# First cosine projections inside the last feed-forward tiles, tiles 0 to 3 quantised singly, low halves on GpSimd

## The edit

Tiles 0 to 3 of the feed-forward input are normalised and quantised one at a time, at four places between softmax steps (`norm_and_quantize`), instead of as two pairs. In the feed-forward stage VectorE normalises the first four tiles of the cosine input before the last hidden tile, and TensorE turns them and projects units 0 to 3 among the turn of the last hidden tile and the last two down products; the squares and sums of units 0 and 1, and the scaling of unit 0, go ahead of the last add. The first value tile is moved to unit 4. The subtraction that forms the low half of every query and key unit goes from VectorE to GpSimd.

```diff
--- before.py
+++ after.py
@@ -857,14 +857,20 @@
         z_scaled, z_power = zq.take(NT * D), zq.take(NT * D)
         f_amax, f_inv = zq.take(NT * D // QB), zq.take(NT * D // QB)
 
-        def quantize_z(v, own, pairs):
-
-            n = 2 * D
-            quantize(v, own, [(z[:, 2 * h:2 * h + 2, :].rearrange("p k d -> p (k d)"),
-                               z_scaled[:, n * h:n * (h + 1)], z_power[:, n * h:n * (h + 1)],
-                               f_amax[:, n * h // QB:n * (h + 1) // QB], f_inv[:, n * h // QB:n * (h + 1) // QB])
-                              for h in pairs],
-                     lambda piece, last: own.bring(last, zq_ready, pairs[0] + piece + 1))
+        def quantize_z(v, own, pieces, n):
+
+            def at(tiles):
+                cols_ = slice(D * tiles[0], D * (tiles[-1] + 1))
+                blocks_ = slice(D * tiles[0] // QB, D * (tiles[-1] + 1) // QB)
+                return (z[:, tiles[0]:tiles[-1] + 1, :].rearrange("p k d -> p (k d)"), z_scaled[:, cols_],
+                        z_power[:, cols_], f_amax[:, blocks_], f_inv[:, blocks_])
+
+            quantize(v, own, [at(tiles) for tiles in pieces],
+                     lambda piece, last: own.bring(last, zq_ready, n + piece))
+
+        def quantized_at(k):
+
+            return k + 1 if k < NT // 2 else NT // 2 + (k - NT // 2) // 2 + 1
 
         def four_heads(a):
             return a.rearrange("p b (h s) -> p b h s", s=S2)
@@ -1055,17 +1061,22 @@
                 own.bring(v.tensor_tensor(xk, xk, psum[:, 7, 0:D], ALU.add), cres_done, k + 1)
                 tile_stats(v, own, xk, k, next_n)
 
+            def norm_and_quantize(k):
+                norm_x(v, own, b, next_n, next_j, tiles=(k,))
+                quantize_z(v, own, ((k,),), k + 1)
+
             soft(0)
             for k in range(NT):
                 if k + 1 < NT:
                     soft(k + 1)
                 if k >= 1:
                     add(k - 1)
+                if k == NT - 1:
+                    norm_and_quantize(2)
                 weigh(k)
                 if k in (NT - 3, NT - 2):
-                    g = k - (NT - 3)
-                    norm_x(v, own, b, next_n, next_j, tiles=(2 * g, 2 * g + 1))
-                    quantize_z(v, own, (g,))
+                    norm_and_quantize(k - (NT - 3))
+            norm_and_quantize(3)
             add(NT - 1)
 
 
@@ -1107,11 +1118,14 @@
                                      start=i == 0, stop=i == len(FK) - 1)
                 last.then_inc(down_psum, 1)
 
+            def turn_next(g):
+                transpose_z(pe, j + 1, lambda k: pe.wait_ge(z_ready, NT * (j + 1) + k + 1), pairs=(g,), first_bank=7 - g)
+
             pe.wait_ge(ffn_w_in, 16 * 3)
-            transpose_z(pe, j, lambda k: pe.wait_ge(zq_ready, k // 2 + 1), pairs=(0,), first_bank=4)
+            transpose_z(pe, j, lambda k: pe.wait_ge(zq_ready, quantized_at(k)), pairs=(0,), first_bank=4)
             pe.wait_ge(zT_ready, 4 * j + 1)
             gate_up(0)
-            transpose_z(pe, j, lambda k: pe.wait_ge(zq_ready, k // 2 + 1), pairs=(1, 2, 3), first_bank=4)
+            transpose_z(pe, j, lambda k: pe.wait_ge(zq_ready, quantized_at(k)), pairs=(1, 2, 3), first_bank=4)
             for k in range(NT):
                 if k + 1 < NT:
                     if k % 2:
@@ -1119,10 +1133,22 @@
                     gate_up(k + 1)
                 if k == 0:
                     pe.wait_ge(zT_ready, 4 * j + 2)
+                if k == NT - 1:
+                    break
                 turn(k)
                 if k >= 1:
                     down(k - 1)
+            turn_next(0)
+            down(NT - 2)
+            pe.wait_ge(zT_ready, 4 * (j + 1) + 1)
+            turn_next(1)
+            pe.wait_ge(hid_made, NT)
+            cosine_project(pe, j + 1, 0)
+            cosine_project(pe, j + 1, 1)
+            turn(NT - 1)
+            cosine_project(pe, j + 1, 2)
             down(NT - 1)
+            cosine_project(pe, j + 1, 3)
 
         def ffn_act(a, own, j):
@@ -1139,6 +1165,10 @@
                 if k + 1 < NT:
                     silu(k + 1)
                 q = k % 2
+                if k == NT - 1:
+                    for g in range(2):
+                        keep_zT(a, j + 1, pairs=(g,), first_bank=7 - g)
+                    cosine_act_step(a, 0)
                 a.wait_ge(ht_psum, k + 1)
                 if k >= 2:
...
@@ -1170,10 +1200,13 @@
             hidden(0)
             for k in range(NT):
                 if k + 1 < NT:
+                    if k + 1 == NT - 1:
+                        norm_x(v, own, b, next_n, next_j, tiles=range(NT // 2))
                     hidden(k + 1)
                 if k >= 1:
                     add(k - 1)
-            norm_x(v, own, b, next_n, next_j, tiles=range(NT // 2))
+            cosine_dve_step(v, own, 0)
+            cosine_dve_step(v, own, 1)
             add(NT - 1)
 
 
@@ -1188,21 +1221,20 @@
         x_root, x_inv = r.take(2 * NT, CH), r.take(2 * NT, CH)
         VALUES_AFTER = {3: [0], 6: [1], 9: [2], 12: [3], 15: [4], 17: [5], 18: [6], 19: [7]}
 
+        def cosine_project(pe, j, u):
+            if u >= 4:
+                pe.wait_ge(cx_scaled, u - 3)
+            if u % 4 == 0:
+                pe.wait_ge(zT_ready, 4 * j + u // 4 + 1)
+            if u == 0:
+                pe.wait_ge(cos_w_in, 16 * 2)
+            w_ = cwkv[:, :, 0:CH * CD] if u % 2 else cwq
+            for c in range(DC):
+                last = pe.matmul(psum[:, u % 4, :], zT[:, c, u // 2 * P:(u // 2 + 1) * P], w_[:, c, :],
+                                 start=c == 0, stop=c == DC - 1)
+            last.then_inc(cx_psum, 1)
+
         def cosine_pe(pe, own, j):
-            def project(u):
-
-                if u >= 4:
-                    pe.wait_ge(cx_scaled, u - 3)
-                if u % 4 == 0:
-                    pe.wait_ge(zT_ready, 4 * j + u // 4 + 1)
-                if u == 0:
-                    pe.wait_ge(cos_w_in, 16 * 2)
-                w_ = cwkv[:, :, 0:CH * CD] if u % 2 else cwq
-                for c in range(DC):
-                    last = pe.matmul(psum[:, u % 4, :], zT[:, c, u // 2 * P:(u // 2 + 1) * P], w_[:, c, :],
-                                     start=c == 0, stop=c == DC - 1)
-                last.then_inc(cx_psum, 1)
-
             def turn_parts(u):
                 pe.wait_ge(cx_split, u + 1)
...
-            for u in range(UNITS + 4):
-                if u == 2:
+            for u in range(4, UNITS + 4):
+                if u < UNITS:
+                    cosine_project(pe, j, u)
+                turn_parts(u - 4)
+                if u == 4:
                     transpose_z(pe, j, lambda k: pe.wait_ge(z_ready, NT * j + k + 1), pairs=(2, 3), first_bank=4)
-                if u < UNITS:
-                    project(u)
-                if u >= 4:
-                    turn_parts(u - 4)
+                    value_tile(0)
                 for k in VALUES_AFTER.get(u, []):
                     value_tile(k)
...
-        def cosine_act(a, own):
+        def cosine_act_step(a, u):
...
+        def cosine_act(a, j):
+            cosine_act_step(a, 1)
+            for u in range(2, UNITS + 4):
+                if u == 3:
+                    keep_zT(a, j, pairs=(2, 3), first_bank=4)
+                cosine_act_step(a, u)
             a.wait_ge(cx_split, UNITS)
+
+        def cosine_values_dve(v, own, k):
+            v.wait_ge(cv_psum, k + 1)
+            own.bring(v.tensor_copy(v_pairs[:, k, :, :, 0:CD],
+                                    psum[:, 6 + k % 2, :].rearrange("p (m o x) -> p m o x", o=2, x=CD)),
+                      cv_ready, k + 1)
+
+        def cosine_dve_step(v, own, u):
+            if u < UNITS:
+                v.wait_ge(cx_squared, u + 1)
+                v.reduce_sum(out=x_root[:, u], in_=x_square[:, u % 2], axis=AX.X).then_inc(cx_summed, 1)
+            if 1 <= u <= UNITS:
+                i = u - 1
+                v.wait_ge(cx_root, i + 1)
+                own(v.tensor_scalar(x_root[:, i], x_root[:, i], 1e-12 / QK, None, ALU.max))
+                own.wait()
+                own(v.reciprocal(x_inv[:, i], x_root[:, i]))
+                own.wait()
+                if i >= 4:
+                    v.wait_ge(cx_high, i - 3)
+                    v.wait_ge(cx_split, i - 3)
+                v.tensor_tensor(x_unit[:, i % 4], psum[:, i % 4, :].rearrange("p (h x) -> p h x", h=CH),
+                                x_inv[:, i].unsqueeze(2).to_broadcast([P, CH, CD]), ALU.mult).then_inc(cx_scaled, 1)
+            for k in VALUES_AFTER.get(u - 1, []):
+                cosine_values_dve(v, own, k)
 
...
+        def cosine_pool(g):
+            for i in range(UNITS):
+                g.wait_ge(cx_scaled, i + 1)
+                g.wait_ge(cx_high, i + 1)
+                g.tensor_tensor(x_parts[:, i % 4, :, 1], x_unit[:, i % 4], x_parts[:, i % 4, :, 0],
+                                ALU.subtract).then_inc(cx_split, 1)
+            g.wait_ge(cx_split, UNITS)
```

(39 more changed lines are left out.)

## The computation

```python
x = x + _L0_xattn_ref(_layernorm(x), ctx, mask, ...)      # 16 heads, 77 keys, softmax
x = x + _L0_ffn_ref(_layernorm(x), w_gate, w_up, w_down)
x = x + _L1_attn_ref(_layernorm(x), Wq, Wkv, Wo)

def fp4_linear(x, w):          # both are rounded in blocks of 16 to scale * {0, .5, 1, 1.5, 2, 3, 4, 6}
    return einsum("bsk,nk->bsn", fp4_quant_dequant(x), fp4_quant_dequant(w))

def _L0_ffn_ref(x, ...):
    return fp4_linear(silu(fp4_linear(x, w_gate)) * fp4_linear(x, w_up), w_down)

def _L1_attn_ref(x, ...):      # 8 heads of 64
    q, k = l2norm(x @ Wq), l2norm(k_of(x @ Wkv))
    p = exp(q @ k.T * 16 - 16)
    return (p @ v / p.sum(-1)) @ Wo
```

## Where the time went without the edit

| what | value |
|---|---|
| median of 3 runs | 3216.59 us (3211.52 to 3217.14) |
| the profiled execution's own time | 3211.83 us, span 3210.1 us |
| mean granted TensorE clock | 0.939 |
| PE / DVE / ACT / POOL busy | 2788.0 (87%) / 2388.1 (74%) / 1367.0 (43%) / 631.3 us (20%) |
| the chain that ended last | PE 54%, DVE 33%, issue 5%, ACT 4%, DMA 2%, POOL 1% |
| mean of a GpSimd tensor_tensor, 128x512 f32 (L2123) | 1319 ns |
| mean of a VectorE low half, 128x512 (L1306), first batch | 681 ns |
| busy in 452 to 525 us, first batch (cosine stage and first head) | PE 68.67, DVE 60.01, ACT 54.05, POOL 5.63 us |

### Its profile

The page is one execution under the profiler, slowest core; times in us unless marked ns, Lnnn a source line. Parts: engine busy times, 40 slices in busy tenths (PEclk is TensorE's granted clock), DMA queues, the critical chain, the costliest instruction groups (busy, mean ns, idle before and its releaser), DMA issues.

```text
span 3210.1 us, 37523 instructions
## 1 busy us (share of the span) xinstructions
PE 2788.0 (87%) x12768; PEld 1626.3 (51%) x12768; DVE 2388.1 (74%) x4871; ACT 1367.0 (43%) x2547; POOL 631.3 (20%) x425
## 2 busy tenths in 40 slices
PE   3668899998899998899996899990579999999998
PEld 2555654455654454764444764440246556466564
DVE  6996788997788997788996784018866676766766
ACT  2744237745327755317752326545721221412314
POOL 2561002341001342001342000001000130400304
PEclk9989899999899999899998899995769999999999
DMA  5010000101000001000103000103010000000000
GB/s 165 1 47 1 1 1 17 26 12 51 1 1 14 24 17 51 1 1 11 27 18 64 2 1 14 25 17 109 9 22 1 1 14 1 14 1 1 14 1 14
DMA packets 57132, 65.11 MB, mean 20 GB/s; under 512 B 27415, under 2 KB 46348, under 8 KB 56306
## 3 DMA queue, kind: packets, MB, share of 16 engines
q1 hardware_dynamic: 56945, 62.75, 7.2%
HBM read 44.53 MB, written 9.19 MB: 17 GB/s over the span
## 4 chain that ended last, share of the span: by engine, by line
PE 54%; DVE 33%; issue 5%; ACT 4%; DMA 2%; POOL 1%; SPq 0%; DVEq 0%; ACTq 0%; POOLq 0%
PE psum L1888 14%; DVE arena L580 6%; PE psum L414 5%; PE psum L1088 4%; PE psum L1948 4%; PE psum L936 3%; PE psum L1202 3%; DVE arena L575 3%; PE psum L1106 3%; PE psum L914 2%; DVE arena L738 2%; PE psum L927 2%; DVE z_both L1615 1%; DVE arena L588 1%; PE psum L1221 1%
## 5 line engine op out<-in xcount | busy, mean ns | idle before, releaser
L1888 PE MATMUL psum<-weights,arena 128*128 128x384 f16 x3072 | 535.0, 329 | 4.9 <-DVE arena L2244 3.9
L414 PE MATMUL psum<-arena,weights 128*128 128x512 f32 (+1 forms) x1024 | 524.2, 594 | 5.0 <-ACT arena L492 5.0
L492 ACT ACTIVATE arena<-psum,minus_scale 128x512 f32<-128x512 f32 x512 | 350.7, 686 | 217.4 <-PE psum L414 215.5
L2247 DVE SCALAR_TENSOR_TENSOR arena<-psum,arena 128x384 f32<-128x384 f32 x480 | 295.8, 616 | 194.4 <-PE psum L1888 184.4
L1888 PEld LDWEIGHTS psum<-weights,arena 128*128 128x128 f16 x3072 | 304.4, 99 | 194.3 <-issue 9.2
L635 POOL TENSOR_TENSOR arena<-arena 128x1024 f32<-128x1024 f32 x96 | 206.2, 2148 | 505.5 <-DVE arena L580 505.1
L257 POOL TENSOR_SCALAR shifted<-mean_var 128x4 f32<-128x4 f32 x40 | 9.8, 245 | 1277.1 <-DVE mean_var L234 1277.1
L2123 POOL TENSOR_TENSOR arena<-arena 128x512 f32<-128x512 f32 x112 | 147.4, 1319 | 510.1 <-ACT arena L2062 499.2
L580 DVE TENSOR_TENSOR_SCAN arena<-weights,arena 128x1026 f32<-128x1026 f32 x96 | 220.4, 2296 | 13.3 <-ACT weights L485 2.4
L414 PEld LDWEIGHTS psum<-arena,weights 128*128 128x128 f32 (+1 forms) x1024 | 166.2, 163 | 99.4 <-ACT arena L492 12.5
L404 PE MATMUL psum<-arena 128*128 128x512 f16 x512 | 194.5, 380 | 4.2 <-DMA arena<-arena 4.2
(11 more groups left out here) (345 smaller groups left out, 5227.9 us busy)
## 6 DMA issues: line engine op xcount, KB each, us to landing
arena<-arena SPq DMA_DIRECT2D x64, 128.0 KB, 2.3
arena<-head_inv SPq DMA_DIRECT2D x32, 256.0 KB, 3.4
weights<-in_qkv SPq DMA_DIRECT2D x2, 3072.0 KB, 15.4
weights<-gate_upT_kept SPq DMA_DIRECT2D x4, 1408.0 KB, 6.0
x_all<-in_x SPq DMA_DIRECT2D x4, 1024.0 KB, 12.3
weights<-in_cWkv SPq DMA_DIRECT2D x4, 1024.0 KB, 10.3
out<-x_all SPq DMA_DIRECT2D x4, 1024.0 KB, 4.4
weights<-downT_kept SPq DMA_DIRECT2D x4, 640.0 KB, 7.0
```

Of the source, the lines that this page charges most:

```text
L414: pe.matmul(psum[0:rows, 3 + turn % 2, :], value_and_ones(kt, hd), expd[:, i % 2, :], start=kt == 0, stop=kt == NT - 1).then_inc(pv2_done, 1)
L492: a.activation(expd[:, i % 2, :], psum[:, i % 3, :], ACT.Exp, bias=minus_scale[:, :], scale=SCALE / QK ** 2).then_inc(exp_done, 1)
L1888: last = pe.matmul(psum[:, n % PROJ_BANKS, 0:W3], zT_parts[:, of_z, c, k * P:(k + 1) * P], w_parts[:, c, e, of_w, :], start=c == 0 and j == 0,
L2247: step_ = v.scalar_tensor_tensor(qkv[:, k, :], src, router_w[:, k, e:e + 1], qkv[:, k, :], ALU.mult, ALU.add)
```

## Measured

New time over old: 1.0021, so close to no change.

The changed kernel took 3221.49 us (median of 13 runs, 3220.86 to 3227.3). The runs of before beside it have a median of 3216.59 us, and the ratio is 1.0021 with a 95% interval of 1.0012 to 1.0029: 0.2% slower, which is 4.9 us between the medians and some 7 us by the ratio. Its profiled execution took 3222.47 us, with a span of 3220.8 us.

A forecast was written before the change was run, and what follows sets the result against it. TensorE was taken to set the pace. Terms of -0.6, +1.3 and -1.3 us sum to -0.6 per batch, -2.4 for four, about -4 with VectorE's new slack: 3212 us, range 3196 to 3230.

The forecast's parts named there:

- the blocked queue: Feed-forward end, TensorE's queue: tile 6's down product, waiting for a late VectorE add, keeps projections out of the 4.56 us hole.
- Step 1, the softmax end: Softmax end: first single tile brings work forward about 2.1 us, late tile 3 gives back about 1.5; net -0.6 us per batch.
- Step 2, the feed-forward end: Feed-forward end: the 1.35 us norm delays the last hidden tile, gains and losses behind it about cancel; +1.3 us per batch.
- a longer hole that costs more clock: Ahead of the down product; with the held-up first turn, 3 us per batch slower, 3228 us; slower overall had chance 0.27.
- a first turn held up by the low halves on GpSimd: Low halves queue behind the second half's rstd; with the longer hole, 3 us per batch slower, 3228 us; slower overall 0.27.
- Step 3, the cosine stage's end: Cosine stage's end: TensorE's 1.02 us wait for VectorE's low halves and a few small ones go; -1.3 us per batch.

## Looking back

### Why the prediction was wrong, though it saw the blocked queue

The kernel became 0.21% slower (3221.49 us; ratio 1.0012 to 1.0029), where 3212 us and a range of 3196 to 3230 had been given, with a slight gain as the likeliest case. The time lies in the range; the direction was wrong. Two terms of its sum failed: the softmax end, put at -0.6 us per batch, measured +0.8, and the feed-forward end, put at +1.3, measured +2.7.

**The main cause.** The change moves four projections of the cosine stage to the end of the feed-forward stage, to fill a hole in which TensorE waits for VectorE to quantise the last hidden tile. But in TensorE's queue the down product of tile 6 stands ahead of them, and it waits for an add which VectorE does only after that same quantisation. So the projections cannot start in the hole. The norm that they need has moved ahead of the quantisation and makes the hole longer: 4.56 us before, 6.78 us after. With nothing but the down product moved behind the second pair of transposes and the first two projections, in the changed kernel with its quantisation in pairs, the time fell from 3218.60 to 3201.87 us, ratio 0.9955 to before. The queue's order decides whether these early projections win or lose, and it is worth 4.2 us per batch.

**Where the change's three parts went.** The low halves on GpSimd gain: alone on the kernel before they gave 3209.84 us, ratio 0.9981. The reordered feed-forward end loses: the change without its single tiles took 3218.60 us, 8.8 us more than with the low halves alone. The single tiles lose: with them the kernel took 3221.49 us, 2.9 us more still, though from another set of runs and with intervals that overlap; in the traces the stretch that holds them is 0.9 us longer per batch.

**Step 1, the softmax end: wrong sign.** The prediction had the first single tile bring everything behind it forward by 2.1 us, and the late one give back 1.5, net -0.6 us per batch. From the weighing ahead of all four tiles to the second hidden tile the stretch became 0.8 us longer instead (46.3 against 45.5 us). Both terms were off. Forward: the next weighing came 0.9, 1.1, 1.1 and 2.0 us earlier in the four batches. VectorE was free 1.9 us earlier in the first batch, but then stood idle for 1.05 us: it had to wait for TensorE's values product. The prediction took the chain's way through VectorE as the whole limit and did not look at how close TensorE was behind. Back: 4.0 us in the first batch, and 1.4 to 1.6, as priced, in the others. Two tiles, 2 and 3, went into the last two holes, of 2.08 and 2.32 us, at 4.0 us each, and only one had been priced. Nearly the whole loss is the first batch's 3.1 us; why that batch is so much dearer than the others was not followed up.

**Step 2, the feed-forward end: right mechanism, half the size.** The prediction had the blocked queue, a last hidden tile 1.35 us late, nothing won or lost behind it, and so +1.3 us per batch. From the second hidden tile to the copy of the last turned unit a batch takes 119.1 us in the changed kernel and 116.4 us in the kernel before with the low halves alone on GpSimd: 2.7 us. What was missed is the wait ahead of the norm. The reciprocal deviations of the first four tiles are made on GpSimd from statistics that VectorE closes only with the add just before, so VectorE idles 1.47 us and then norms for 1.38 us. The last hidden tile is 2.4 us late, where 1.35 had been counted. That shows in TensorE's waits: its hole and the two small waits behind it were 4.56, 0.61 and 0.25 us and are 6.79, 0.21 and 0.69, which is 2.3 of the 2.7 us. The two small ones do cancel, as predicted. With the statistics closed one add earlier the kernel without single tiles went from 3218.60 to 3215.61 us, though with intervals that overlap.

**TensorE's clock hardly enters this loss, but it scatters the times.** The prediction named two ways to end slower: a longer hole that costs more clock, and a first turn held up by the low halves on GpSimd. By the second TensorE lost 0.21 us in the first batch. As to the first, the down product behind the hole takes 5.21 us in the changed kernel and 2.95 us at full clock; the granted clock of the 5 us behind the hole is 0.55, then 1.00. But the kernel before pays nearly as much behind its shorter hole: there the turn and the down product took 1.54 and 3.99 us, and take 0.82 and 2.95 us at full clock, 1.8 us lost in all, against 2.3. By an estimate from the granted clock and TensorE's busy time in each trace, half of the time in which it works at the lower of its two levels, the cost per batch is 1.9 us before and with the low halves alone, and 2.0 us in the changed kernel. What differs is how long the lower level lasts behind one and the same hole. With the norm put behind the last hidden tile TensorE waits 4.99 us in every batch; the lower level lasted 3.4 us in three batches, where the stretch took 117.7 us, and 13.7 us in the last, where it took 121.9. What decides this is not shown. It also hides gains: when the hole shrank from 6.79 to 5.13 us, the down product behind it took 5.75 instead of 5.0 us. The Trainium skill, "TensorE: Matmul & The Clock Gate", section "HAM oscillation — how this bites in real kernels", describes this pattern for waits on DMA: waits between bursts of products throttle the clock, and each next burst begins slow. The trace agrees, with a wait for VectorE (0.55 behind a wait of 6.78 us).

**Step 3, the cosine stage's end: right.** Predicted -1.3 us per batch; with the low halves alone the same stretch is 1.1 us shorter than before (116.4 against 117.5 us) and the whole 4.5 us faster. The wait of 1.02 us for the last low halves is gone. One low half takes 1.16 us on GpSimd and took 0.68 us on VectorE; it stays off the path because GpSimd idles beside it. The Trainium skill, "GPSIMD Engine Reference", section "3.1 Elementwise — side-by-side cycle accounting", measures 1.96 times VectorE's time for a larger two-input operation. The ratio here is 1.7.

**The sum.** The parts measured in the traces come to 0.8 + 2.7 - 1.1 = 2.4 us per batch, 10 us for four; the predicted ones to -0.6 per batch. Steps 1 and 2 are off by 1.4 us each, and either alone would have turned the sign. The profiled span grew by 10.7 us, so these parts account for nearly all of it. The medians differ by 4.9 us only, since the profiled execution of the kernel before was one of its quicker ones (3211.83 us against a median of 3216.59).

Not settled is why putting the norm behind the last hidden tile made the whole kernel slower (3228.39 us). Its last batch and 8 us in stretches that the edit did not touch go with a lower granted clock (0.935 over the whole execution, 0.938 in the changed kernel); why the clock was granted less in the untouched stretches is open.

### What to carry to other kernels

Work that is meant for an engine's hole must stand in that engine's queue ahead of the instruction that waits, not behind it: for every wait near the hole, look up what releases it and whether that comes after the very work that makes the hole. What the filler needs must be ready early too, down to the last small statistic, and must not be made by the engine that everybody is waiting for. When one engine is relieved on the chain, ask how far behind the next one is; the gain ends there. And a stretch that is to price an edit must begin ahead of the first instruction that the edit moves: counted from one weighing later, the single tiles seemed to cost 2.1 us per batch, and cost 0.8.

### What the runs showed of the hardware

A hole on TensorE has a second price behind it. After holes of 5.0 to 6.8 us the next down product took 4.5 to 5.8 us, against 2.95 us at full clock, and even a hole of 2.00 us was followed by 4.66 us (granted clock 0.63 over those 4.6 us). This price does not follow the length of the hole: behind a hole of 4.99 us the lower level lasted 3.4, 6.8 or 13.7 us, and the stretch around it took 117.5 to 117.7, 118.7, or 121.8 to 122.0 us. So kernels with the same hole lay 4 us apart in one stretch of one batch by the clock alone. At this size of effect, stretches compared batch by batch said more than one total.
